# A second state pair's input u moved from GpSimd to TensorE in a Mamba scan kernel; two small factors moved to ScalarE

**Profiler page.** One profiled execution on the slowest core, in us unless ns is written; L12 is line 12 of the kernel. 1 busy time (PEld: TensorE's weight loads), 2 busy tenths in 40 slices (PEclk: granted clock), 3 DMA queues, 4 the chain that ended last, 5 costly groups with the idle time before them and its releaser, 6 DMA issues. The chain is left out here.

```text
span 2332.2 us, 33155 instructions
## 1 busy us (share of the span) xinstructions
PE 1932.4 (83%) x11490; PEld 1583.6 (68%) x11490; DVE 1900.5 (81%) x3365; ACT 1648.8 (71%) x3022; POOL 2097.3 (90%) x1509
## 2 busy tenths in 40 slices
PE   4676988888888888888888898888889888888787
PEld 2555676766767676676777777677676767667676
DVE  4878879798888879888887887879888887888861
ACT  4464776768677686877778687776868777686555
POOL 1799999999999999999999999999999999999960
PEclk8787999999999999999999999999999999999899
DMA  2304031040402104040220404013040401304000
GB/s 79 146 1 155 1 127 38 9 156 1 146 19 98 67 1 164 1 146 19 74 91 1 156 9 146 19 56 109 1 146 19 142 23 43 122 1 146 19 1 18
DMA packets 71545, 158.29 MB, mean 68 GB/s; under 512 B 11601, under 2 KB 37713, under 8 KB 71121
## 3 DMA queue, kind: packets, MB, share of 16 engines
q1 hardware_dynamic: 71376, 156.18, 19.4%
HBM read 146.71 MB, written 9.44 MB: 67 GB/s over the span
## 5 line engine op out<-in xcount | busy, mean ns | idle before, releaser
L1591 POOL TENSOR_TENSOR ring<-ws_sb,bcb 128x1024 f32<-128x1024 f32 x448 | 1057.6, 2367 | 9.6 <-DMA bcb<-rows 9.6
L1598 POOL TENSOR_TENSOR ring<-ring,bcb 128x1024 f32<-128x1024 f32 x368 | 869.0, 2363 | 52.3 <-DVE state L1246 52.0
L907 ACT ACTIVATE psum_da<-dt,a_sb 128x512 f32<-128x512 f32 x896 | 594.4, 685 | 280.7 <-DVE ring L1234 223.2
L1234 DVE TENSOR_TENSOR_SCAN ring<-psum_da,state,ring 128x512 f32<-128x512 f32 x532 | 652.2, 1267 | 25.4 <-ACT psum_da L907 22.3
L608 PE MATMUL psum_y<-ident,ring 128*128 128x128 f32 x4096 | 540.0, 280 | 73.2 <-POOL ring L1598 72.1
L608 PEld LDWEIGHTS psum_y<-ident,ring 128*128 128x128 f32 x4096 | 481.7, 144 | 144.1 <-POOL ring L1598 94.2
L1234 DVE TENSOR_TENSOR_SCAN psum_da<-psum_da,state,ring 128x512 f32<-128x512 f32 x252 | 324.0, 1286 | 49.1 <-POOL ring L1591 46.6
L652 PE MATMUL psum_f<-h_t,w_sb 128*128 128x256 f32 x1000 | 247.6, 395 | 22.9 <-DVE ws_sb L1283 11.0
L662 PE MATMUL psum_f<-w_sb,wide 128*128 128x257 f32 x960 | 225.7, 385 | 18.5 <-ACT wide L1050 18.5
L652 PEld LDWEIGHTS psum_f<-h_t,w_sb 128*128 128x128 f32 x1000 | 187.4, 196 | 63.2 <-DVE ws_sb L1283 13.7
L662 PEld LDWEIGHTS psum_f<-w_sb,wide 128*128 128x128 f32 x960 | 178.1, 192 | 44.7 <-ACT wide L1050 22.0
(11 more groups left out here) (235 smaller groups left out, 3057.9 us busy)
## 6 DMA issues: line engine op xcount, KB each, us to landing
bcb<-rows SPq DMA_DIRECT2D x224, 512.0 KB, 5.6
x_in<-x SPq DMA_DIRECT2D x17, 512.0 KB, 5.3
bcb<-rows SPq DMA_DIRECT2D x32, 256.0 KB, 4.2
x<-x SPq DMA_DIRECT2D x15, 512.0 KB, 3.8
out<-x SPq DMA_DIRECT2D x15, 512.0 KB, 2.8
w_sb<-w SPq DMA_DIRECT2D x2, 1024.0 KB, 9.5
w_in_sb<-w_in SPq DMA_DIRECT2D x1, 1024.0 KB, 5.6
rows<-rows_sb SPq DMA_DIRECT2D x16, 64.0 KB, 1.6
```

The lines of the kernel that those rows point to most:

```text
L907: e.activation(dst, dt_of(c, m), ACT.Exp, scale=a_sb[:, m, 2 * i + a:2 * i + a + 1]).then_inc(s_da, 1)
L1234: e.tensor_tensor_scan(dst, in0, in1, 0.0 if first(c) else state[:, m, n:n + 1], ALU.mult, ALU.add).then_inc(s_scan, 1)
L1591: e.tensor_tensor(ring[:, p % RING, :, :], wb, bcb[:, 2 * i:2 * i + 2, 0, :], ALU.mult).then_inc(s_u, 1)
L1598: e.tensor_tensor(ring[:, p % RING, :, :], ring[:, p % RING, :, :], bcb[:, 2 * i:2 * i + 2, 1, :], ALU.mult).then_inc(s_p_pool, 1)
```

**Starting point.**

- median of the timed runs: 2330.99 us
- profiled execution's own time: 2334.04 us
- span in the trace: 2332.2 us
- mean granted TensorE clock: 0.945
- GpSimd (POOL) busy: 2097.3 us (90%)
- TensorE (PE) busy: 1932.4 us (83%)
- VectorE (DVE) busy: 1900.5 us (81%)
- ScalarE (ACT) busy: 1648.8 us (71%)
- chain that ended last, by engine: POOL 19%, PE 9%, DVE 5%, issue 4%, ACT 3%

**Reference program.**

```python
x_path = silu(x_path)                       # 512 channels
dt = softplus(dt_in * W_dt[:, 0] + b_dt); lam = sigmoid(lam_in)
dA = exp(A * dt)                            # per channel and state, 16 states
Bx = Br * x_path
u = (1 - lam) * dt * dA * Bx_prev + lam * dt * Bx
h = dA * h + u                              # over 4096 rows
y = sum(h * C) over the 16 states
y = (y + x_path * D) * silu(z);  out = y @ W_out.T
# then: x + layernorm(out); layernorm, w1 (256 -> 1024), gelu, layernorm, w2 (1024 -> 256), layernorm, residual
```

**Modification.** TensorE makes u for two pairs of states of the eight, 3 and 7, and not for 7 alone. ScalarE makes twice as many diagonals of B for it. 1 - lambda, made by three GpSimd instructions after an exponential, is now exp(-softplus) on ScalarE; the inner variance of the FFN's norm goes from GpSimd to ScalarE. Another set of nine steps per chunk has its product with C on VectorE (1, 2, 3 and 3 in the four tiles, where it was 2, 1, 4 and 2). The tables of places are changed throughout; the lines of w's turning and of its copy are kept below.

```diff
-DVE_PAIRS = ((3, 4), (6,), (2, 4, 5, 6), (1, 5))
+DVE_PAIRS = ((2,), (1, 5), (3, 4, 6), (1, 3, 6))
...
+    ("lw0", -4, 1), ("lq0", -4, 2), ("lw1", 2, 2), ("lq1", 5, 2), ("lw2", 5, 1), ("lq2", 7, 2), ("lw3", 14, 0),
+    ("lq3", 16, 0), ("wt0", 1, 0), ("wt1", 7, 1), ("wt2", 15, 0), ("wt3", 21, 1), ("gt0", 14, 2), ("gt1", 19, 2),
...
-    "ssm_rows": -17, "fac_x": -23, "fac_bc": -12, "fac_attn": 42, "fac_ffn": 46, "fac_hid0": 58, "fac_hid1": 67,
-    "fac_last0": 58, "fac_last1": 68, "norm_x": -23, "move_x": -21, "silu_x": -18, "lam": -11, "turned": -13,
...
-    "qdiag": -6, "soft": -15, "sines": -12, "rows": -7, "diag0": 1, "diag1": 4, "w0": 3, "w1": 10, "w2": 21, "w3": 24,
...
+    "ssm_rows": -18, "fac_x": -24, "fac_bc": -15, "fac_attn": 45, "fac_ffn": 45, "fac_hid0": 57, "fac_hid1": 67,
+    "fac_last0": 58, "fac_last1": 68, "norm_x": -23, "move_x": -22, "silu_x": -19, "lam": -10, "turned": -13,
+    "qdiag": -5, "soft": -16, "sines": -9, "rows": -8, "diag0": -6, "diag1": -3, "diag2": 3, "diag3": 3, "w0": 2,
...
-    "om": -9, "bc": -15, "scale_bc": -12, "angles": -13, "rope": -11, "hid0": 57, "hid1": 66,
+    "bc": -17, "scale_bc": -12, "angles": -12, "rope": -9,
...
-    PE_PAIR = NP - 1
+    PE_PAIRS = (NP // 2 - 1, NP - 1)
+    N_PE = len(PE_PAIRS)
...
+        def u_by_pe(k, i):
+
+            return N_PE * k + sum(j <= i for j in PE_PAIRS)
+
+        def u_by_pool(k, i):
+
+            return (NP - N_PE) * k + i + 1 - sum(j <= i for j in PE_PAIRS)
...
-            def make_u_pe(c, m):
+            def make_u_pe(c, m, i):
                 after_read(f"wt{m}", c)
-                w.wait_ge(s_diag, 2 * (c + 1))
-                p = (KE * c + m) * NP + PE_PAIR
+                w.wait_ge(s_diag, 2 * (N_PE * c + PE_PAIRS.index(i) + 1))
+                p = (KE * c + m) * NP + i
                 for a in range(2):
                     da_bank_free(w, p, a)
                     for j in range(NJ):
                         ins = e.matmul(da_bank(p, a)[:, j * P:(j + 1) * P], w_turned[m][:, j * P:(j + 1) * P],
-                                       bcb[:, 2 * PE_PAIR + a, 0, j * P:(j + 1) * P], start=True, stop=True)
+                                       bcb[:, 2 * i + a, 0, j * P:(j + 1) * P], start=True, stop=True)
                 ins.then_inc(s_u_pe, 1)
 
             def add_up(c, m, i):
...
-                if i == PE_PAIR - 1 and live(now):
-                    make_u_pe(now, m)
+                if i + 1 in PE_PAIRS and live(now):
+                    make_u_pe(now, m, i + 1)
...
             def hidden_factors(c, half):
-                _, _, rstd2, nmr2 = small["hidden"]
+                _, mv2, rstd2, nmr2 = small["hidden"]
                 sl = slice(2 * half, 2 * half + 2)
-                w.wait_ge(s_hid_var, 2 * c + half + 1)
+                w.wait_ge(s_var["hidden"], 2 * c + half + 1)
+                step(e.activation(nmr2[:, 0, sl], mv2[:, sl, 0], ACT.Square))
+                after_step()
+                for j in range(2 * half, 2 * half + 2):
+                    ins = e.activation(nmr2[:, 0, j:j + 1], nmr2[:, 0, j:j + 1], ACT.Relu, scale=-1.0, bias=mv2[:, j, 1:2])
+                step(ins)
+                after_step()
                 if c:
                     wait_read(w, f"dn{half}a", c - 1)
...
-                    if i == PE_PAIR:
+                    if i in PE_PAIRS:
...
             def make_diagonals(c, a):
+                i = PE_PAIRS[a // 2]
                 w.wait_ge(s_bcols, c + 1)
-                w.wait_ge(s_u_pe, KE * c)
-                for j in range(NJ):
-                    ins = e.activation(bcb[:, 2 * PE_PAIR + a, 0, j * P:(j + 1) * P], ident[:, :], ACT.Identity,
+                if c:
+                    w.wait_ge(s_u_pe, u_by_pe(KE * c - 1, i))
+                for j in range(NJ):
+                    ins = e.activation(bcb[:, 2 * i + a % 2, 0, j * P:(j + 1) * P], ident[:, :], ACT.Identity,
                                        scale=b_cols[:, j, a:a + 1])
                 ins.then_inc(s_diag, 1)
 
...
+                wait_read(w, "ssm", c)
+                e.activation(lam_e[:, :], ssm[:, :, 2 * NS + 1], ACT.Softplus).then_inc(s_lam, 1)
...
-            def lam_exp(c):
-                wait_read(w, "ssm", c)
-                w.wait_ge(s_om, c)
-                e.activation(lam_e[:, :], ssm[:, :, 2 * NS + 1], ACT.Exp).then_inc(s_lam, 1)
+            def one_minus_lambda(c):
+
+                w.wait_ge(s_lam, c + 1)
+                if c:
+                    wait_read(w, "ncs", c - 1)
...
             def make_u(p):
                 c, m, i = p // STEPS, p // NP % KE, p % NP
-                if i == PE_PAIR:
+                if i in PE_PAIRS:
                     return
...
-            def hidden_var(c, half):
-                _, mv2, _, nmr2 = small["hidden"]
-                sl = slice(2 * half, 2 * half + 2)
-                w.wait_ge(s_var["hidden"], 2 * c + half + 1)
-                w.wait_ge(s_rstd["hidden"], 2 * (c - 1) + half + 1)
-                step(e.tensor_tensor(nmr2[:, 0, sl], mv2[:, sl, 0], mv2[:, sl, 0], ALU.mult))
-                after_step()
-                step(e.tensor_tensor(nmr2[:, 0, sl], mv2[:, sl, 1], nmr2[:, 0, sl], ALU.subtract))
-                after_step()
-                e.tensor_scalar(nmr2[:, 0, sl], nmr2[:, 0, sl], 0.0, None, ALU.max).then_inc(s_hid_var, 1)
-
-            def one_minus_lambda(c):
-                w.wait_ge(s_lam, c + 1)
-                if c:
-                    wait_read(w, "ncs", c - 1)
-                step(e.tensor_scalar(om[:, :], lam_e[:, :], 1.0, None, ALU.add))
-                after_step()
-                e.tensor_tensor(om[:, :], om[:, :], minus_one[:, :], ALU.pow).then_inc(s_om, 1)
-
...
-                pe_b = rows_tm[:, :, 4 * PE_PAIR:4 * PE_PAIR + 4].rearrange("p j (n a) -> p j n a", a=2)[:, :, :, 0]
-                w.wait_ge(s_diag, 2 * c)
-                e.tensor_copy(b_cols[:, :, :], pe_b).then_inc(s_bcols, 1)
+                w.wait_ge(s_diag, 2 * N_PE * c)
+                for n, i in enumerate(PE_PAIRS):
+                    pe_b = rows_tm[:, :, 4 * i:4 * i + 4].rearrange("p j (n a) -> p j n a", a=2)[:, :, :, 0]
+                    ins = e.tensor_copy(b_cols[:, :, 2 * n:2 * n + 2], pe_b)
...
```

More of the change, by code:

```diff
@@ L20 @@
 SCAN_TABLE = "natural_log_exp_and_others"
-DVE_PAIRS = ((3, 4), (6,), (2, 4, 5, 6), (1, 5))
+DVE_PAIRS = ((2,), (1, 5), (3, 4, 6), (1, 3, 6))
 FILLS = (
[4 rows of a table removed]
-    ("px3", -19, 3), ("prep_w", -20, 2), ("prep_bias", -11, 3), ("prep_mean", 3, 3), ("r34", -18, 0), ("dtp", -16, 0),
[4 rows of a table removed]
[4 rows of a table added]
+    ("px3", -19, 3), ("prep_w", -20, 2), ("prep_bias", -11, 3), ("prep_mean", 3, 3), ("r34", -18, 3), ("dtp", -16, 1),
[4 rows of a table added]
 )
@@ L43 @@
 PE_AT = {
-    "dn0": (54, 54, 55), "dn1": (62, 64, 65), "sq0": 56, "sq1": 66,
+    "dn0": (54, 54, 54), "dn1": (63, 63, 65), "sq0": 55, "sq1": 66,
 }
 ACT_AT = {
-    "ssm_rows": -17, "fac_x": -23, "fac_bc": -12, "fac_attn": 42, "fac_ffn": 46, "fac_hid0": 58, "fac_hid1": 67,
-    "fac_last0": 58, "fac_last1": 68, "norm_x": -23, "move_x": -21, "silu_x": -18, "lam": -11, "turned": -13,
[4 rows of a table removed]
+    "ssm_rows": -18, "fac_x": -24, "fac_bc": -15, "fac_attn": 45, "fac_ffn": 45, "fac_hid0": 57, "fac_hid1": 67,
+    "fac_last0": 58, "fac_last1": 68, "norm_x": -23, "move_x": -22, "silu_x": -19, "lam": -10, "turned": -13,
[4 rows of a table added]
 }
 DVE_AT = {
-    "nmr_x": -23, "nmr_ffn": 46, "x_stats": -23, "ssm": -16, "sums": -12, "cum": -12, "lambda": -7, "w0": -6,
-    "q0": -1, "w1": 2, "q1": 4, "w2": 7, "q2": 7, "w3": 17, "q3": 18, "blast": 24, "attn_sum": 43, "hid0": 57,
-    "hid_out0": 58, "hid1": 67, "hid_out1": 68, "last_sum0": 58, "last_sum1": 70,
+    "nmr_x": -24, "nmr_ffn": 46, "x_stats": -26, "ssm": -16, "sums": -12, "cum": -12, "lambda": -7, "w0": -3,
+    "q0": -3, "w1": 5, "q1": 6, "w2": 6, "q2": 8, "w3": 15, "q3": 16, "blast": 24, "attn_sum": 45, "hid0": 57,
+    "hid_out0": 58, "hid1": 67, "hid_out1": 68, "last_sum0": 60, "last_sum1": 69,
 }
 POOL_AT = {
-    "om": -9, "bc": -15, "scale_bc": -12, "angles": -13, "rope": -11, "hid0": 57, "hid1": 66,
+    "bc": -17, "scale_bc": -12, "angles": -12, "rope": -9,
 }
@@ L65 @@
 SP_AT = {
-    "x": -25, "rows": -10, "pieces": -8, "blast": 20, "res": 47, "out": 77,
+    "x": -26, "rows": -12, "pieces": -12, "blast": 18, "res": 47, "out": 75,
 }
@@ L183, in block_kernel @@
         om = sb("om", [P, NJ])
-        minus_one = sb("minus_one", [P, NJ])
         eps_sb = sb("eps_sb", [P, 3])
@@ L190, in block_kernel @@
         b_last = sb("b_last", [P, NS])
-        b_cols = sb("b_cols", [P, NJ, 2])
+        b_cols = sb("b_cols", [P, NJ, 2 * N_PE])
         rows_sb = sb("rows_sb", [NSSM, TC])
@@ L244, in block_kernel @@
         s_nmr = {n: semaphore("s_nmr_" + n) for n in ("x", "ffn")}
-        s_hid_var, s_ms, s_rms = semaphore("s_hid_var"), semaphore("s_ms"), semaphore("s_rms")
```

(69 more changed lines are left out.)

**Forecast.** GpSimd was taken to bound the kernel before, and TensorE, at about 128 us a chunk plus 5 to 6 idle, the kernel after. About 3 us less a chunk over 16 chunks gave 2331 - 48 = 2283 us, range 2240 to 2330.

**Outcome.** Run time went down by 2.9%.

The kernel after takes 2262.39 us (median of 4 runs, 2261.01 to 2264.48), against 2330.36 us for the kernel before in the same rounds. The ratio is 0.971, with an interval of 0.969 to 0.973: it is 68 us, 2.9%, faster. The forecast was 2283 us with a range of 2240 to 2330.

A forecast was written before the change was run, and what follows sets the result against it.

The forecast's parts named there:

- That GpSimd set the period before: GpSimd, mid-run in the kernel before: busy 133.9 us of 140, filling a chunk's period of about 137 us.
- The cost taken from GpSimd: One u of seven leaves GpSimd: 9.5 us of products and about 2.5 us of small instructions a chunk.
- That the period would fall by about 3 us, 48 us in all: Chunk period: 133.5 to 134.5 us, about 3 us less than before, 48 us over 16 chunks.
- a few us on the tail: ScalarE's wait for the inner variance, at the tail of the run: said to give a few microseconds there.
- That TensorE would bound at about 128 us of work a chunk, plus 5 to 6 us idle: TensorE after the change: 9 to 11 us added to some 118, making it the fullest engine, with 5 to 6 idle.
- Its added work: TensorE's 32 more matmuls of 128 columns a chunk, at 0.28 to 0.35 us each: 9 to 11 us.
- The 9 to 10 us of idle time that the forecast read for the kernel before: TensorE's idle time in the kernel before, beside its waits for GpSimd's products: 9 to 10 us a chunk.
- That GpSimd, at 119 us a chunk, no longer bounds: GpSimd after the change: its work falls to about 119 us a chunk, so it stops setting the period.
- the wait of ScalarE for the inner variance off the path but for the tail: ScalarE's wait of 8.6 us in two chunks: off the path, giving a few microseconds only at the tail.
- The strongest way to the other side, 2345 us: TensorE keeps 9 to 10 us idle beside 128 of work: period 138 us, about 2345 us; slower had chance 0.15.

**Why the prediction was right in its number and wrong in its bound.**

"Loads" below means which engine does the work that the change moves (the u of the second pair; the two small factors, 1 - lambda and the inner variance), "places" the tables of steps with the set of nine steps whose product with C VectorE makes, and a chunk's period the time from one chunk to the next. Differences between kernels are taken between their ratios to the kernel before.

**What made the kernel faster is the work taken from GpSimd, in places that fit.** With both the u of the second pair and the small factors back on GpSimd, in the new places, the kernel took 2380.2 us against 2262.4: the loads are worth 114 us by the ratios to the kernel before. The new places by themselves cost: with the loads of before they are 2.0% slower than the kernel before, 46 us. That 114 less 46 is the 68 us measured follows from how they are reckoned and confirms nothing by itself. With u alone back the kernel is 52 us slower than the kernel after, with the small factors alone back 39 us; 23 of the 114 us come only with both. The tables and VectorE's set of steps were never changed one without the other, so what either does is open.

**That GpSimd set the period before: right.** It was busy 134 us in 140. With the u back on it, at 128.9 us of work a chunk, the period is 135.9 us and the chain that ended last lies 63% on it.

**The cost taken from GpSimd: right in size.** I said 9.5 us of products and 2.5 us of small instructions a chunk; its busy time fell by 11.4 us a chunk (131.1 to 119.7).

**That the period would fall by about 3 us, 48 us in all: low, 4.4 us (136.6 to 132.3) and 65.5 us.** The rest of the 71 us between the spans lies at the ends, 8.0 us given back after the last chunk's rows are stored and 2.5 us lost ahead of the first. I had put a few us on the tail.

**That TensorE would bound at about 128 us of work a chunk, plus 5 to 6 us idle: this step failed, and the period came out close by luck.** Its added work was sized at 9 to 11 us a chunk. The trace has two records for each float32 matmul of the early u (the u that TensorE makes), and the two overlap, so their mean length oversizes it; by busy time these matmuls rose from 159.7 us to 265.4 us, 6.6 us a chunk. In equal places, with the second pair's u alone put back, they are 134.5 us, so the second pair itself costs 8.2 us a chunk and the new places took 1.6 off the first. The rest of TensorE's work shrank at the same time: the 4096 records that add up y (one for each of these matmuls, which transpose) went from 540.0 to 519.8 us. The mean granted clock rose from 0.945 to 0.969 of 2.4 GHz, and in the stretch from 1280 to 1420 us from 0.96 to 0.99, while the engine was busy 129 us of 140 instead of 122. In sum TensorE went from 120.8 to 125.0 us a chunk over the whole run. In the two middle stretches of 140 us, scaled to a period, it went from 118 us of work and 19 us idle to 122 and 10, where the forecast had 128 and 5 to 6: the work was put 6 us too high and the idle time 5 us too low, and the two errors nearly cancel. The 9 to 10 us of idle time that the forecast read for the kernel before, beside the waits for GpSimd, does not come out of its rows either: 19 less 4.2 is over 14. And TensorE does not set the pace: with three quarters of the second pair's matmuls left out, 54 us less of busy time, the kernel took 2257.8 us, 9 us less by the ratios and 5 by the medians. Had TensorE's work alone set the time, nearly all of the 54 would have come back.

**What does set the pace now is not one full engine; which waits do is not shown.** The waits of GpSimd in the kernel before, 700 to 1541 us, some six chunks (engine, line, releaser, total us, times, longest):

```profile
POOL ring L1598 <- DVE state L1246: 13.9, 13, 2.2
```

The waits of GpSimd and VectorE in the kernel after, in the same stretch:

```profile
POOL ring L1621 <- DVE state L1267: 55.6, 32, 3.9
...
DVE ring L1255 <- ACT psum_da L922: 28.5, 26, 3.0
DVE ring L1255 <- ACT ring L922: 26.6, 13, 3.1
```

GpSimd waits 42 us more for VectorE's scans, about 7 us a chunk: these are the 11.4 us of work taken from it less the 4.4 us by which the period fell. So the relief was spent in waits, and only part came out as time. VectorE in its turn waits 55 us for dA from ScalarE (9.4 us in the kernel before), 13 of these times, about 2 us each, for the dA of TensorE's pairs, which goes to the ring. That invites the reading of a loop of three engines, but no run shows it: with the loads of before in the new places, at 2380 us and 139.7 us a chunk, these two waits are 27.0 and 26.0 us, nearly the same. They come with the places and not with the second pair, and what they cost is open. The Trainium skill, "Perfetto Trace Analysis", section "Identifying Performance Opportunities", says that TensorE's matmul busy share is not a good measure of how near it is to its limit. This case agrees so far: TensorE's busy share is the highest of all, 92% of a middle stretch, and relieving it paid a sixth at most.

**That GpSimd, at 119 us a chunk, no longer bounds: only half right.** It is not full, and still its time counts. It idles 12.6 us a chunk, and yet about 2.4 us a chunk of small work (GpSimd's busy time is 1953.7 us there, 38.9 more) on spare tiles, for which nobody waits, made the kernel 25 us slower. Part of it stood right ahead of the rotation of B and C for the next chunk; VectorE's wait for the matrices made from that went from 35.1 to 57.8 us. GpSimd's idle time is mostly ahead of its products with C, where it waits for scans (155.9 us in all). That the order explains the 25 us is likely and not shown: with the real factors on GpSimd the same wait is 51.2 us, and that kernel is 13 us slower still. The forecast also had the wait of ScalarE for the inner variance off the path but for the tail. With both small factors back the kernel is 39 us slower, some 14 us more than the spare work costs, and ScalarE waits 17.5 us in six chunks for the inner variance; no run put it back without 1 - lambda, so its own share is open.

**The strongest way to the other side, 2345 us, because turning, copy and early u stand in line on TensorE.** It did not come about in this kernel. The wait for the copy of the turned w, 66.7 us before, is all but gone from the early u, which waits 25 and 24 us (its two groups, with w in different tiles), most of it for banks of PSUM that VectorE frees. TensorE kept some 10 us idle a chunk, as this way had it, but its work was 122 us and not 128. But the danger was real: with the places of the kernel before and only the moves that the second early u needs, the same loads took 2459.3 us, 5.3% more than the kernel before. There one of the groups of the early u stood 80 us for banks, against 21. I had not priced the re-laying at all, in either direction. Which of its moves counts stays open; so does what VectorE or ScalarE alone would give, since no run took work from VectorE, or from ScalarE without giving it to GpSimd.

**What to carry to other kernels.**

When the one full engine is relieved, do not count all of it as time gained: here 11.4 us taken from an engine that was 96% busy gave 4.4 us, and the rest turned into waits for the scans. A move of load and the schedule around it are one change: both new was 2.9% faster; new places with the old loads were 2.0% slower, and new loads in places close to the old ones 5.3%. An engine's idle share does not say that small work on it is free: 2.4 us a chunk of work that nobody waits for, on an engine idle 12.6 us a chunk, cost 25 us in all. Look at the instruction that follows it in program order, and ask who waits for that. Size added work by the busy time of its group and not by count times mean, where records overlap.

**What was not expected of the hardware.**

- A power of 128 x 4 elements on GpSimd takes 1.04 us, more than four times the 0.23 us of the addition to a constant on the same tile. It was 16.7 of the 39.9 us that the small work now moved to ScalarE took on GpSimd in the kernel before (16.7 and 3.7 for 1 - lambda; 7.0, 6.3 and 6.2 for the inner variance).
- A product of two float32 operands of 128 x 1024 takes 2.37 us on GpSimd; VectorE takes 0.681 us for 128 x 512, so 1.36 us for as much, with one of its operands in PSUM. The Trainium skill, "GPSIMD Engine Reference", section "Engine selection", has about a factor of 2 for such operations; here it is 1.74.
- The same 4096 records of TensorE, which add up y, took from 519.8 to 551.6 us in the kernels of this case, and the mean granted clock does not order them: 519.8 us at 0.969 in the kernel after, 540.0 at 0.945 in the kernel before, but 551.6 at 0.956 with the second pair's u back on GpSimd, and 530.5 at 0.941 with the new loads in the old places. The idle time of TensorE ahead of them follows them more closely (19.1, 73.2, 89.9 and 59.5 us, in this order), though not strictly in the other kernels; no run isolates a cause. The row of the highest:

```profile
L617 PE MATMUL psum_y<-ident,ring 128*128 128x128 f32 x4096 | 551.6, 284 | 89.9 <-POOL ring L1621 89.5
```
